# A mixture of experts in three float32r products of split weights and tokens, two experts to a matmul, with a shorter gating

**Trace summary.** The page is one execution under the profiler, slowest core; times in us unless marked ns, Lnnn a source line. Parts: engine busy times, 40 slices in busy tenths (PEclk is TensorE's granted clock), DMA queues, the critical chain, the costliest instruction groups (busy, mean ns, idle before and its releaser), DMA issues. The chain is left out here.

```text
span 2133.5 us, 37690 instructions
## 1 busy us (share of the span) xinstructions
PE 2036.1 (95%) x10864; PEld 952.8 (45%) x10864; DVE 1638.9 (77%) x2529; ACT 1306.4 (61%) x2516; POOL 228.7 (11%) x542
## 2 busy tenths in 40 slices
PE   7999999999999999799999889999999999999897
PEld 4643333333333333488888543333333333333254
DVE  5358999999899994377877558989889898899144
ACT  2307777777777777333332225777777777777554
POOL 2000000000000000123322200000000000000045
PEclk9959999999999998899999987999999999999557
DMA  8621211121112110000000160221111211111001
GB/s 288 209 48 29 37 39 32 37 48 32 39 32 53 33 32 3 1 1 0 0 0 1 63 157 18 41 47 32 40 33 38 48 32 40 33 39 18 2 20 59
DMA packets 82955, 93.43 MB, mean 44 GB/s; under 512 B 38953, under 2 KB 51890, under 8 KB 82866
## 3 DMA queue, kind: packets, MB, share of 16 engines
q1 hardware_dynamic: 81906, 91.60, 18.5%
q10 hardware_dynamic: 960, 0.85, 0.1%
HBM read 60.42 MB, written 31.98 MB: 43 GB/s over the span
## 5 line engine op out<-in xcount | busy, mean ns | idle before, releaser
L840 DVE TENSOR_REDUCE minus_max<-psum 128x1 f32<-128x1024 f32 x1024 | 1207.0, 1220 | 154.2 <-PE psum L708 151.0
L812 ACT ACTIVATE scratch<-psum 128x512 f32<-128x512 f32 x2048 | 1068.5, 603 | 376.0 <-PE psum L749 362.2
L749 PE MATMUL psum<-q_stack,k_stack 50*128 50x512 f32 x2048 | 818.0, 475 | 25.1 <-ACT scratch L812 24.6
L708 PE MATMUL psum<-k_stack,q_stack 48*128 48x512 f32 x2048 | 694.4, 453 | 22.5 <-DVE z_res L857 11.8
L732 PE MATMUL psum<-scratch,v_group 128*32 128x512 f32 x4096 | 563.4, 623 | 4.1
L708 PEld LDWEIGHTS psum<-k_stack,q_stack 48*128 48x128 f32 x2048 | 318.1, 192 | 551.1 <-DVE minus_max L840 454.3
L749 PEld LDWEIGHTS psum<-q_stack,k_stack 50*128 50x128 f32 x2048 | 340.4, 189 | 219.6 <-ACT scratch L812 199.0
L998 PE MATMUL psum<-expert_w_sb,scratch 128*128 128x256 f32 x1024 | 236.2, 382 | 0.1
L998 PEld LDWEIGHTS psum<-expert_w_sb,scratch 128*128 128x128 f32 x1024 | 189.8, 190 | 29.1 <-DVE scratch L1229 3.3
L732 PEld LDWEIGHTS psum<-scratch,v_group 128*32 128x32 f32 x4096 | 83.3, 109 | 141.3 <-ACT scratch L812 83.4
L688 POOL TENSOR_TENSOR max_parts<-turned,zeros 128x32 fp32r<-128x32 f32 x64 | 16.3, 254 | 1040.5 <-DVE turned L846 1040.5
(11 more groups left out here) (120 smaller groups left out, 1239.9 us busy)
## 6 DMA issues: line engine op xcount, KB each, us to landing
q_stack<-q_parts SPq DMA_DIRECT2D x384, 64.0 KB, 2.2
k_stack<-k_parts SPq DMA_DIRECT2D x192, 128.0 KB, 4.3
q_parts<-scratch SPq DMA_DIRECT2D x16, 1024.0 KB, 4.2
k_parts<-scratch SPq DMA_DIRECT2D x8, 1024.0 KB, 4.3
x_res<-in_x SPq DMA_DIRECT2D x8, 512.0 KB, 7.0
q_stack<-max_parts SPq DMA_DIRECT2D x256, 4.0 KB
out<-x_res SPq DMA_DIRECT2D x8, 512.0 KB, 2.9
expert_w_sb<-in_expert_w SPq DMA_DIRECT2D x2, 1024.0 KB
```

The source lines that it names most:

```text
L708: ins = pe.matmul(m.psum[:, S_BANK + 2 * slot + kh, :], m.q_stack[rows, half_r % 4, pair, t * P:(t + 1) * P], m.k_stack[rows, half_r // 2 ...
L749: pe.matmul(m.psum[:, ST_BANK + i % ST_BANKS, :], m.k_stack[rows, r // 2 % 2, h // 2, s * P:(s + 1) * P], m.q_stack[rows, r % 4, h // 2, : ...
L812: act.activation(probs[s % P_SLOTS][:, h, :], m.psum[:, ST_BANK + i % ST_BANKS, :], ACT.Exp, scale=SCALE).then_inc(exp_done, 1)
L840: dve.tensor_reduce(m.minus_max[:, par, unit:unit + 1], banks, AX.XY, ALU.max, negate=True).then_inc(item_done, 1)
```

**Old kernel.**

| | us |
|---|---|
| median of 3 runs (2119.41 to 2126.56) | 2126.08 |
| the profiled execution's own time | 2135.44 |
| its span | 2133.5 |
| PE busy | 2036.1 (95%) |
| DVE busy | 1638.9 (77%) |
| ACT busy | 1306.4 (61%) |
| POOL busy | 228.7 (11%) |

**Reference program.**

```python
x = L0_attn_x
x = x + _layernorm(_L0_attn_ref(_layernorm(x), ...))   # 16 heads of 16
x = x + _layernorm(_L0_ffn_ref(_layernorm(x), ...))    # the mixture, below
x = x + _layernorm(_L1_attn_ref(_layernorm(x), ...))   # k and v shared by the heads
x = x + _layernorm(_L1_ffn_ref(_layernorm(x), ...))    # a product in the frequency domain

# the mixture: 8 experts, 2 null experts, the best 2 of 10 for each token
gate_logits = x @ gate_w.T + gate_b
gate_probs = jax.nn.softmax(gate_logits, axis=-1)
weights, selected = jax.lax.top_k(gate_probs, TOP_K)
true_mask = selected < NUM_TRUE
true_weights = weights * true_mask
denom = true_weights.sum(axis=-1, keepdims=True)
denom = jnp.where(denom > 0, denom, jnp.ones_like(denom))
norm_w = (true_weights / denom).astype(x.dtype)
one_hot = jax.nn.one_hot(selected, NUM_EXPERTS, dtype=norm_w.dtype)
combine_w = jnp.einsum('tk,tke->te', norm_w, one_hot)[:, :NUM_TRUE]
expert_out = jnp.einsum('td,edh->teh', x, expert_w) + expert_b[None, :, :]
out = jnp.einsum('te,teh->th', combine_w, expert_out)
```

**Patch.** Before the mixture, ScalarE rounds the expert weights to float32r (`w_high`, in the place of `k_stack`), and VectorE subtracts what is left (`w_low`, in the place of `q_stack`). The tokens are split the same way, pair by pair (`x_high`, `x_low`). A bank of two experts takes six float32r matmuls with 512 columns in place of four float32 ones with 256. Both tiles of a set follow one another, the sets take turns in two pairs of banks, and VectorE adds all experts of a tile into one sum `y`. The gate takes the best two logits first and computes two exponentials a token in place of ten. The sum of `x` and the normalised `u` moves from VectorE to GpSimd. The rows of ones in `k_stack` are kept in DRAM and loaded again before the second attention. The weights of the first projection are held for that stage only.

```diff
 # setup, and the projection of layer 1
+            sp.wait_ge(loads.ones_set, 1)
+            sp.dma_start(ones_dram, m.k_stack[ROWS:ROWS + PARTS, :, :, :]...).then_inc(loads.ones_stored, 16)
...
+        if shared:
+            for side in range(2):
+                row = side * ROW_TILE + ROWS
+                sp.dma_start(m.k_stack[row:row + PARTS, :, :, :]..., ones_dram).then_inc(stacks.ones_loaded, 16)
 # attention, the last period of layer 0, ScalarE
                 if not shared and r == HALVES - 1:
                     nxt["scalar"](act, "u")
+                    nxt["scalar"](act, "weights")
 # mixture
+    def use_bank(s, t):
+        return 2 * (s % 2) + t
 # GpSimd
             if on(J, r, 2):
                 take_rstd(0, u_stats, u_rstd, p + 3)
+            if on(J, r, 2):
+                x_pair = m.x[:, bass.ds(2 * p + 4, 2), :]
+                ge_bare(pool, u_normal, p + 3)
+                pool.tensor_tensor(x_pair, x_pair, un, ALU.add).then_inc(u_added, 1)
                 take_rstd(2, x1_stats, x1_rstd, p + 3)
 # TensorE
-        def experts(p, par, t, sets):
+        def experts(p, par, sets):
             for s in sets:
-                use = 2 * SETS * p + SETS * t + s
-                ge(pe, set_read, use - SETS + 1)
-                for half in range(2):
+                for t in range(2):
+                    if not isinstance(p, int) or SETS * p + s >= 2:
+                        pe.wait_ge(added, 4 * (SETS * p + s - 2) + 3 + t)
+                    if s == 0 and t == 0:
+                        pe.wait_ge(low_ready, p + 1)
+                    dst = m.psum[:, E_BANK + use_bank(s, t), :]
                     for k in range(KC):
-                        ins = pe.matmul(m.psum[:, E_BANK + s, half * D:(half + 1) * D], xt[par][:, k, t, :],
-                                        m.expert_w[:, k, 2 * s + half, :], start=(k == 0), stop=(k == KC - 1))
-                ins.then_inc(set_full, 1)
+                        w = [part[:, k, 2 * s:2 * s + 2, :].rearrange("p e n -> p (e n)") for part in (w_high, w_low)]
+                        pe.matmul(dst, x_high[par][:, k, t, :], w[0], start=(k == 0), stop=False)
+                        pe.matmul(dst, x_high[par][:, k, t, :], w[1], start=False, stop=False)
+                        ins = pe.matmul(dst, x_low[par][:, k, t, :], w[0], start=False, stop=(k == KC - 1))
+                    ins.then_inc(set_full, 1)
 ...
             if on(J, r, 0):
-                if not first:
-                    experts(p, par, 0, range(2, SETS))
-                experts(p, par, 1, range(0, 2))
+                experts(p, par, range(2, 3))
             if isinstance(J, int) and p == -1:
-                experts(0, 0, 0, range(0, SETS))
+                pe.wait_ge(w_split, KC)
+                experts(0, 0, range(0, 2))
             if on(J, r, 1):
                 pe.wait_ge(weights_ready, p + 2)
                 ...                                       # the gate weights of pair p+1 are turned
             if on(J, r, 0):
-                experts(p, par, 1, range(2, 3))
+                experts(p, par, range(3, SETS))
             if on(J, r, 1):
                 pe.wait_ge(wt_ready, p + 2)
+                ge(pe, low_ready, p + 2)
                 ...                                       # weights times expert_b
-            if on(J, r, 0):
-                experts(p, par, 1, range(3, SETS))
 # ScalarE
                 ge(act, set_full, 2 * SETS * p)
+                act.copy(flat(x_high[nxt]), m.psum[:, XT_BANK, :])
                 act.copy(flat(xt[nxt]), m.psum[:, XT_BANK, :]).then_inc(xt_ready, 1)
...
-                act.activation(exps[:, :, :], logits[:, :, :], ACT.Exp).then_inc(exps_ready, 1)
+                act.activation(exps[:, :, :], below[:, :, :], ACT.Exp).then_inc(exps_ready, 1)
...
+        if part == "weights":
+            for k in range(KC):
+                act.copy(w_high[:, k, :, :], m.expert_w[:, k, :, :]).then_inc(w_rounded, 1)
 # VectorE, gate_logits
-            dve.tensor_tensor(logits[:, :, :], logits[:, :, :], over(top_logits[:, :, 0], GATES),
+            dve.tensor_tensor(below[:, :, :], top_logits[:, :, 0:2], over(top_logits[:, :, 0], 2),
                               ALU.subtract).then_inc(shifted, 1)
+            dve.max_index(where[:, 0, :], top_logits[:, 0, :], logits[:, 0, :])
+            step(dve.max_index(where[:, 1, :], top_logits[:, 1, :], logits[:, 1, :]))
             step(dve.tensor_copy(index[:, :, :], where[:, :, 0:2]))
             step(dve.tensor_scalar(real[:, :, :], index[:, :, :], float(EXPERTS), None, ALU.is_lt))
 # VectorE, gate_weights
             dve.wait_ge(exps_ready, p + 2)
-            step(dve.tensor_reduce(exps_sum[:, :], exps[:, :, :], AX.X, ALU.add))
-            step(dve.reciprocal(inverse[:, :], exps_sum[:, :]))
-            step(dve.tensor_tensor(gates[:, :, :], exps[:, :, :], over(inverse[:, :], GATES), ALU.mult), bare=True)
-            dve.max(top[:, 0, :], gates[:, 0, :])
-            step(dve.max(top[:, 1, :], gates[:, 1, :]), bare=True)
-            dve.max_index(where[:, 0, :], top[:, 0, :], gates[:, 0, :])
-            step(dve.max_index(where[:, 1, :], top[:, 1, :], gates[:, 1, :]))
-            step(dve.tensor_tensor(kept[:, :, :], top[:, :, 0:2], real[:, :, :], ALU.mult))
+            step(dve.tensor_tensor(kept[:, :, :], exps[:, :, :], real[:, :, :], ALU.mult))
             ...                                           # total to weights, as before
 # VectorE, add_experts(p, par, sets): for each set, half and tile
+                        dve.scalar_tensor_tensor(
+                            out=y[par][:, t, :], in0=m.psum[:, E_BANK + use_bank(s, t), half * D:(half + 1) * D],
+                            scalar=weights[:, par, t, 2 * s + half:2 * s + half + 1],
+                            in1=start[:, t, :], op0=ALU.mult, op1=ALU.add).then_inc(added, 1)
+        def split_low(p, nxt):
+            dve.wait_ge(xt_ready, p + 2)
+            dve.tensor_tensor(flat(x_low[nxt]), m.psum[:, XT_BANK, :], flat(x_high[nxt]).bitcast(F32),
+                              ALU.subtract).then_inc(low_ready, 1)
 # VectorE, body
             if now:
-                add_experts(p, par, 0, range(0, 1))
+                add_experts(p, par, range(0, 1))
             ...                                           # u and its statistics
+            if on(J, r, 1):
+                split_low(p, nxt)
             if now:
-                add_experts(p, par, 0, range(1, 2))
+                add_experts(p, par, range(1, 2))
             if on(J, r, 1):
                 gate_logits(p)
             if now:
-                add_experts(p, par, 0, range(2, 3))
+                add_experts(p, par, range(2, 3))
             if on(J, r, 1):
                 gate_weights(p, nxt)
             if ahead:
-                dve.wait_ge(u_normal, p + 3)
-                dve.tensor_tensor(x_pair(p + 2), x_pair(p + 2), un, ALU.add).then_inc(u_added, 1)
                 ge_bare(dve, u_added, p + 3)
                 statistics(2, lambda t: m.x[:, bass.ds(2 * p + 4 + t, 1), :], x1_stats)
             if now:
-                add_experts(p, par, 0, range(3, SETS))
-                add_experts(p, par, 1, range(0, SETS))
+                add_experts(p, par, range(3, SETS))
...
-                step(dve.tensor_tensor(y, even, odd, ALU.add), bare=True)
-                statistics(1, lambda t: y[:, t, :], y_stats)
+                statistics(1, lambda t: y[par][:, t, :], y_stats)
 # VectorE, "early", in the last period of the attention
             body(0, -2)
+            for k in range(KC):
+                dve.wait_ge(w_rounded, k + 1)
+                dve.tensor_tensor(w_low[:, k, :, :], m.expert_w[:, k, :, :], w_high[:, k, :, :].bitcast(F32),
+                                  ALU.subtract).then_inc(w_split, 1)
```

More of the change, by code:

```diff
@@ L168, in __init__, with first_weights, setup @@
         self.projection, self.dft, self.rest = sem("proj_w_loaded"), sem("dft_loaded"), sem("rest_loaded")
+        self.ones_set, self.ones_stored = sem("ones_set"), sem("ones_stored")
         self.n_projection = self.n_dft = self.n_rest = 0
+def first_weights(nc, m, ctx):
+    m.wq0, m.wk0, m.wv0 = (ctx.enter_context(nc.sbuf_tensor(name, [P, KC, D], F32)) for name in ("wq0", "wk0", "wv0"))
 def chunked(w):
     return w.rearrange("(c p) n -> p c n", p=P)
-def setup(nc, m, io, loads):
+def setup(nc, m, io, loads, ones_dram):
     with ExitStack() as ctx:
@@ L184, in _ @@
                 load_x(sp, m, io, c, loads.x_first[c])
+            sp.wait_ge(loads.ones_set, 1)
+            sp.dma_start(ones_dram, m.k_stack[ROWS:ROWS + PARTS, :, :, :].bitcast(F32).rearrange(
+                "s g h t -> s (g h t)")).then_inc(loads.ones_stored, 16)
         @block.scalar
@@ L364, in sync @@
             load_later_weights(sp, m, io, loads)
+        if shared:
+            for side in range(2):
+                row = side * ROW_TILE + ROWS
```

(61 more changed lines are left out.)

31 lines of the change are left out of this document (12 added, 19 removed).

**Effect.** Run time went up by 1.1%.

| | kernel before | kernel after |
|---|---|---|
| median of 20 runs, us | 2119.47 (2090.62 to 2144.93) | 2152.85 (2119.93 to 2179.12) |
| span of the profiled execution, us | 2133.5 | 2150.9 |
| PE busy, us | 2036.1 | 2006.0 |
| DVE busy, us | 1638.9 | 1620.9 |

The ratio after to before is 1.0106, with a 95% interval from 1.0064 to 1.0149: the kernel became slower by some 22 us; the medians lie 33 us apart. (The ratio leaves disturbed runs out, the medians are of all runs.) TensorE and VectorE both have less to do than before, and the kernel ends later.

What follows compares the result with a forecast made beforehand. TensorE was taken to bound the mixture; 6 us saved over 16 pairs, 5 us lost to rounding weights and 3 us saved in the last pair made about -4 us: 2122 us, 8 times in 10 between 2100 and 2146.

Steps and rivals of the forecast that it cites:

- The wait: TensorE before turning the gate weights: idle about 3.1 us in every pair, behind VectorE's third-set additions and eight gate steps.
- a pair at 18.5 us: Mixture stage: 15.4 us of TensorE work plus the new wait make about 18.5 us a pair; 16 pairs save 6 us.
- the strongest way to slower: Mixture: gaps in every pair drop the granted clock to 0.90, 15.4 us become 17.1, time 2149 us; slower by over 0.5%: 0.25.
- the likeliest sum: Whole kernel: shorter pairs, weight rounding and the last pair's saving sum to about -4 us, no change; within 0.5%: 0.48.
- The float32r products: Expert matmuls on TensorE: 48 float32r products at 0.22 us replace 64 float32 records, 10.6 us a pair.
- The other matmuls of a pair: TensorE in the mixture: 4.8 us a pair besides the expert records, which take 14.1 of 18.9 us.
- 18.9 us a pair: Mixture before the change: expert matmuls span 302 us for 16 pairs of tiles, so 18.9 us each.
- the rounding of the weights: Ahead of the mixture: ScalarE's two casts with VectorE's subtractions behind them put 5 us on the path.
- The last pair: End of the mixture: no gate to wait for, so it saves some 3 us.

**Why the prediction was wrong.**

The forecast was 2122 us, no change; measured were 2152.85 us (ratio 1.0106). The main cause of the loss: in the new order TensorE waits 2.9 us in every pair of tiles for the gate weights (to transpose them, the "turning"), and behind each wait it runs some matmuls at half clock, which costs another 1.2 us. The cheaper products save only 2.6 us of that. A pair takes 20.17 us for 18.45 before, 25.8 us over 15 periods. Moving only the turning of the gate weights behind the fourth set of experts brought a pair to 16.92 us and the granted clock back to 1.00.

- **The wait was foreseen and sized right.** The forecast said that VectorE's last additions of the third set and the gate steps behind them would leave TensorE idle for 3.1 us in each pair; 2.9 us were measured.
- **The step that failed is the sum's silence on the clock.** The forecast put a pair at 18.5 us at full clock, and gave the clock as the strongest way to slower: down to 0.90, and 2149 us. That is what happened: 0.91 over ten pairs, and matmuls 0.42 us apart behind each gap for 0.23. With twelve products of no use in the gap the wait stayed, the clock was 1.00 and a pair took 18.95 us, 1.22 less. With the gap built into the kernel before the clock fell to 0.90 with float32 products too. So the clock belonged into the likeliest sum, which put it at nothing: 15 times 1.22, 18 us. That 2149 lies so near to the 2152.85 measured is in part luck: that way to slower priced the clock at 1.7 us a pair, and the products, which it had too cheap, filled the difference.
- **The float32r products were sized a little low.** Taken at 0.22 us each, they run at 0.233: 48 of them make 11.2 us for 10.6, over all pairs some 10 us. They do save: with float32 products in the new order a pair took 22.65 us.
- **The other matmuls of a pair were sized a little low, too.** The forecast took 0.22 us for each of the 64 float32 records as well, from 23 records in 5.13 us; but that time holds the modelled end of the last one. They start 0.216 us apart, which makes 13.8 us for 14.1. Its 18.9 us a pair, 302 us by 16, fit the 18.79 of the 13 periods in the middle (18.45 is the mean with the shorter first and last), so 5.0 us are left for the other matmuls and not 4.8.
- **With these the sum closes.** In the 13 middle periods the clock cost 1.4 us. The forecast of 18.5, plus 1.4 for the clock, 0.6 for the products and 0.2 for the other matmuls, less 0.2 for the wait, gives 20.5 us; 20.55 were measured.
- **Start and end.** 5 us were put on the rounding of the weights; the start of the stage took 8.0 us longer, of which 3.6 were a longer wait for ScalarE's copy behind the casts, 1.8 the first split of tokens, and 1.1 an output product at a low clock. The last pair was to save 3 us; the end of the stage took 3.6 less.
- **The other parts have no share that can be told.** The shorter gating alone, in the kernel before, left a pair at 18.39 us (ratio 0.9996). In the new order it is on the path: with the old gating put back a pair took 22.69 us. The addition of u put back on VectorE left a pair at 20.35.

What stays open: three versions with a mixture of about 300 us, 22 us less than before, have ratios of 0.9885, 0.9898 and 0.9982 to the kernel before, where 22 us would make 0.990. Their medians, over those of the kernel before that ran with them, lie closer together: 0.9895, 0.9909 and 0.9942. The scatter of the first attention (736.5 to 769.7 us) can hide as much, but it was not shown that it is the whole reason.

**What to carry to other kernels.**

When matmuls become cheaper or are put in another order, look first at the short dependent chain that used to hide behind them: count what stands on the matmul engine between the chain's start and its use, before and after. A gap that comes back in every step is to be priced twice, once for the wait and once for the matmuls behind it at half clock: here gaps of 2.9 us paid both, gaps of 1.73 us the first alone. Both orders that shorten the gap gave the stage's loss back: with the use one set later it took 300.6 us, with the chain ahead of the additions 317.4, for 352.9 in the changed kernel and 322.7 before. Each alone left the whole time the same as before within its interval (ratios 0.9982 and 1.0005); the two combined, at 0.9898, turned a loss of 1% into a gain of 1%.

**What the runs showed of the hardware that was not expected.**

A recurring gap of 2.9 us was enough to halve the granted clock behind it (0.50 in the 2 us after it, 0.91 over ten pairs); gaps of 1.73 us in the same place left it at 1.00. It doesn't follow every time: with float32 products in the same order the clock stayed up behind three of 15 such waits. The Trainium skill, page "TensorE: Matmul & The Clock Gate", section "HAM oscillation — how this bites in real kernels", tells of a kernel whose waits between bursts of matmuls throttled the clock anew in every tile; the changed kernel's trace agrees, with 0.50 behind its gaps.

TensorE was made faster by giving it useless work: twelve products more in a pair, and the pair 1.22 us shorter.

A float32 product with 256 columns takes two records that start 0.216 us apart, 1.7 ns a column; a float32r product with 512 columns starts 0.233 us after the one before, 0.46 ns a column, 3.7 times less. The Trainium skill, page "FP8 and Floating Point Precision", section "TensorE Precision Notes", gives true float32 four passes through the array; the trace is near that, at 3.7 times a float32r product.

The median of one kernel's runs says little about a stage: the first attention, which the change leaves as it was but for its last period, differed by 33 us between two profiles (736.5 and 769.7 us), with a clock of 0.92 and 0.58 from 100 to 150 us.
